# Mixing by three bf16 products in place of one float32 product in the cross-attention of a two-layer gated block

### Which function is being tuned?

```python
def _L1_xattn_ref(query, key_value, Wq, bq, Wk, bk, Wv, bv, Wo, bo):
    Q = query @ Wq.T + bq
    K = key_value @ Wk.T + bk
    V = key_value @ Wv.T + bv
    Q = Q.reshape(B, S, NUM_HEADS, HEAD_DIM).transpose(0, 2, 1, 3)
    K = K.reshape(B, T, NUM_HEADS, HEAD_DIM).transpose(0, 2, 1, 3)
    V = V.reshape(B, T, NUM_HEADS, HEAD_DIM).transpose(0, 2, 1, 3)
    scores = jnp.einsum('bhsd,bhtd->bhst', Q, K) * scale
    attn = jax.nn.softmax(scores, axis=-1)
    ctx = jnp.einsum('bhst,bhtd->bhsd', attn, V)
    ctx = ctx.transpose(0, 2, 1, 3).reshape(B, S, D_MODEL)
    return ctx @ Wo.T + bo
...
x = x + jnp.tanh(g_xattn[1]) * _L1_xattn_ref(_layernorm(x, axis=-1), ctx_2048, ...)
```

### What does the change do?

Values are stored as two bf16 parts (upper and rest), and the product with the exponentials becomes three bf16 products. The upper part of an exponential is the upper half of its float32 word, read in place; the rest is a subtraction over 128x1024 elements in each step, on GpSimd for quarters 0, 1 and 2 of a head and on VectorE for quarter 3. A step of mixing then has six bf16 matmuls, alternating between the halves of the array, where there were two float32 ones. In the context phase the second half of a value row is a subtraction of full width on VectorE, and ScalarE copies at full width. Values are loaded in two transfers for each group of four heads where there was one, and the buffer of the spread reciprocal sums lies over the values.

```diff
--- before.py
+++ after.py
@@ -102,10 +102,6 @@
 
             return s - AFTER_TERN if 0 <= s - AFTER_TERN < 2 * NW else None
 
-        def value_row(s):
-
-            return ost[:, s % OR, :, :].rearrange("p r n -> p (r n)").bitcast(F32)
-
         with nc.Block() as block:
             @block.gpsimd
             def _(pool):
@@ -135,7 +131,8 @@
                         sp.dma_start(keys_v[q:q + 1, k].rearrange("o p r t -> p (o r) t"),
                                      ost[:, s % OR, :, :]).then_inc(stored[s % OR], 16)
                     else:
-                        sp.dma_start(values_v[q:q + 1, k].rearrange("o p n -> p (o n)"), value_row(s)).then_inc(stored[s % OR], 16)
+                        sp.dma_start(values_v[q:q + 1, k].rearrange("o p n -> p (o n)"),
+                                     ost[:, s % OR, :, :].rearrange("p r n -> p (r n)")).then_inc(stored[s % OR], 16)
 
                 def load_weights(i):
                     if i >= 3:
@@ -184,6 +181,11 @@
                 t = (j + 6) * QD + u if isinstance(j, int) and j < 2 else (j - 2) * QD + u
                 return ctxN(t)[:, 0, :], ctxN(t)[:, 1, :]
 
+            def value_halves(s):
+
+                v = ost[:, s % OR, :, :].rearrange("p r n -> p (r n)").rearrange("p (g r n) -> p g r n", r=2, n=P)
+                return v[:, :, 0, :], v[:, :, 1, :]
+
             def copy_view(j, u):
 
                 if j == 0:
@@ -217,7 +219,7 @@
                         nc.scalar.activation(ost[:, s % OR, 0, :], psG[:, k, :], ACT.Identity,
                                              bias=bias[:, k:k + 1]).then_inc(hi_out, 1)
                     else:
-                        nc.scalar.copy(value_row(s)[:, 0:D // 2], psG[:, k, 0:D // 2]).then_inc(hi_out, 1)
+                        nc.scalar.copy(value_halves(s)[0], psG[:, k, :].rearrange("p (g n) -> p g n", n=P)).then_inc(hi_out, 1)
 
                 def w_copy(h):
                     act.wait_ge(w_xposed, h + 1)
@@ -279,7 +281,9 @@
                         nc.vector.scalar_tensor_tensor(ost[:, s % OR, 1, :], psG[:, k, :], bias[:, k:k + 1],
                                                        ost[:, s % OR, 0, :], ALU.add, ALU.subtract).then_inc(lo_out, 1)
                     else:
-                        nc.vector.tensor_copy(value_row(s)[:, D // 2:], psG[:, k, D // 2:]).then_inc(lo_out, 1)
+                        hi, lo = value_halves(s)
+                        nc.vector.tensor_tensor(lo, psG[:, k, :].rearrange("p (g n) -> p g n", n=P), hi,
+                                                ALU.subtract).then_inc(lo_out, 1)
 
                 def ternary(i):
 
@@ -1224,7 +1228,7 @@
 
 
 HG = 4
-KV_LOADS = 7
+KV_LOADS = 8
 
 
 def load_keys_values(sp, b, g, keys_dram, values_dram, kst, vst, kv_loaded):
@@ -1236,7 +1240,9 @@
         for n in range(2):
             sp.dma_start(kst[i * HD:(i + 1) * HD, g, :, n * 512:(n + 1) * 512],
                          k_v[bb, g, n, r].rearrange("o d h t -> d (o h) t")).then_inc(kv_loaded[g], 16)
-    sp.dma_start(vst[:, g, :, 0:P], v_v[bb, g].rearrange("o p c n -> p (o c) n")).then_inc(kv_loaded[g], 16)
+    for r in range(2):
+        sp.dma_start(vst[:, g, :, r * VW * HG:r * VW * HG + P],
+                     v_v[bb, g].rearrange("o p c (r n) -> p (o c) r n", r=2)[:, :, r, :]).then_inc(kv_loaded[g], 16)
 
 
 def load_queries(sp, b, g, queries_dram, qst, loaded):
@@ -1330,9 +1336,11 @@
                         deviations(b)
                     pool.wait_ge(rstd_ready, b + 1)
                     nc.gpsimd.memset(kst[3 * HD:, b, :, :], 1.0).then_inc(ones_set, 1)
-                    pool.wait_ge(ones_set, 2 * b + 1)
-                    nc.gpsimd.memset(vst[:, b, :, P:], 1.0).then_inc(ones_set, 1)
-                    pool.wait_ge(ones_set, 2 * b + 2)
+                    pool.wait_ge(ones_set, 3 * b + 1)
+                    nc.gpsimd.memset(vst[:, b, :, P:P + HG], 1.0).then_inc(ones_set, 1)
+                    pool.wait_ge(ones_set, 3 * b + 2)
+                    nc.gpsimd.memset(vst[:, b, :, VW * HG + P:2 * VW * HG], 0.0).then_inc(ones_set, 1)
+                    pool.wait_ge(ones_set, 3 * b + 3)
 
             @block.sync
             def _(sp):
@@ -1513,6 +1521,7 @@
     TC = T // P
     AHEAD, MAXAHEAD = 4, 7
     RING = 8
+    LO_ON_POOL = (0, 1, 2)
     SIDE = P // 2
     NLD = 3
     mixed_v = mixed_dram.rearrange("b r (h d) s -> b h r d s", h=NH)
@@ -1522,7 +1531,7 @@
         sb = lambda name, shape, dt: c.enter_context(nc.sbuf_tensor(name, shape, dt))
         sem = lambda name: c.enter_context(nc.semaphore(name))
         e32 = sb("t_e32", [P, RING, 2, S], F32)
-        spread = sb("t_spread", [P, PRE, KC, S], F32)
+        low = sb("t_low", [P, RING, 2, S], BF16)
         nmax = sb("t_nmax", [P, 2, G, 4], F32)
         nrest = sb("t_nrest", [P, G, 4], F32)
         nparts = sb("t_nparts", [P, P // (4 * G), G, 4], BF16)
@@ -1533,6 +1542,8 @@
         bparts = o.pre[0:1, 1, 1, :, :].rearrange("p c s -> p (c s)").bitcast(BF16)[:, 0:3 * D].rearrange(
             "p (r n) -> p r n", r=3)
         bo_split = sem("t_bo_split")
+        spread = vst[:, :, :, :].rearrange("p g c n -> p (g c n)").bitcast(F32)[:, 0:PRE * KC * S].rearrange(
+            "p (b c s) -> p b c s", b=PRE, c=KC)
         psM = c.enter_context(nc.psum_tensor("t_psM", [P, 2, 2, 512], F32))
         psE = c.enter_context(nc.psum_tensor("t_psE", [P, 2, S], F32))
         psO = c.enter_context(nc.psum_tensor("t_psO", [P, 2, S], F32))
@@ -1542,13 +1553,29 @@
         n1_done, nrest_done, n2_done, n3_done = (sem("t_n1_done"), sem("t_nrest_done"), sem("t_n2_done"), sem("t_n3_done"))
         n_xposed, n_copied = sem("t_n_xposed"), sem("t_n_copied")
         scored, expd = sem("t_scored"), sem("t_expd")
+        lo_dve, lo_pool = sem("t_lo_dve"), sem("t_lo_pool")
         mixed, mix_cleared, sums_added = sem("t_mixed"), sem("t_mix_cleared"), sem("t_sums_added")
         copied_out = sem("t_copied_out")
         stored = [sem(f"t_stored{i}") for i in range(2)]
 
+        def upto(quarters, head, u):
+
+            return head * len(quarters) + sum(q <= u for q in quarters)
+
+        LO_ON_DVE = tuple(u for u in range(4) if u not in LO_ON_POOL)
+
+        def wait_lo(eng, head, u):
+            pool = u in LO_ON_POOL
+            eng.wait_ge(lo_pool if pool else lo_dve, upto(LO_ON_POOL if pool else LO_ON_DVE, head, u))
+
         def slot(h, u):
 
             return (h * 4 + u) % RING
+
+        def upper(h, u):
+
+            return e32[:, slot(h, u), :, :].rearrange("p i s -> p (i s)").bitcast(BF16).rearrange(
+                "p (i s w) -> p i s w", i=2, w=2)[:, :, :, 1]
 
         def ahead(b, h, u, n):
 
@@ -1635,6 +1662,7 @@
                     if h in (10, 13):
                         b = (h - 10) // 3
                         sp.wait_ge(o.rsums_stored, 16)
+                        sp.wait_ge(mixed, ((LAST * NH) + G * (b + 2)) * 4 + RING)
                         load_rsums(sp, b, spread[:, b, :, :], o.rsum_dram, o.rsum_loaded[b])
 
                 def batch(b):
@@ -1669,6 +1697,16 @@
 
             @block.gpsimd
             def _(pool):
+                def halves(b, h, u):
+                    head = b * NH + h
+                    if u in LO_ON_POOL:
+                        before = upto(LO_ON_DVE, head, u)
+                        if not (isinstance(before, int) and before == 0):
+                            pool.wait_ge(lo_dve, before)
+                        pool.wait_ge(expd, head * 8 + 2 * u + 2)
+                        nc.gpsimd.tensor_tensor(low[:, slot(h, u), :, :], e32[:, slot(h, u), :, :], upper(h, u),
+                                                ALU.subtract).then_inc(lo_pool, 1)
+
                 def max_parts(b, g):
 
                     k = b * G + g
@@ -1690,8 +1728,13 @@
                 nc.gpsimd.memset(o.bones[:, :], 1.0).then_inc(o.bones_set, 1)
                 pool.wait_ge(zeros_set, 1)
                 max_parts(0, 0)
+                for n in range(AHEAD):
+                    halves(*ahead(0, 0, 0, n))
                 def batch(b):
                     for _, h, u in steps(b):
+                        b2, h2, u2 = ahead(b, h, u, AHEAD)
+                        if within(b2, h2):
+                            halves(b2, h2, u2)
                         if due := group_at(b, h, u, SPLIT_AT):
                             max_parts(*due)
                 for b in range(B):
@@ -1746,11 +1789,23 @@
                                             banks_of(place_of_max(b, m)).rearrange("p a t -> p (a t)"),
                                             AX_X, ALU.max, negate=True).then_inc(maxed, 1)
 
+                def halves(b, h, u):
+                    head = b * NH + h
+                    if u in LO_ON_DVE:
+                        dve.wait_ge(expd, head * 8 + 2 * u + 2)
+                        nc.vector.tensor_tensor(low[:, slot(h, u), :, :], e32[:, slot(h, u), :, :], upper(h, u),
```

(37 more changed lines are left out.)

### Where does the old version spend its time?

One profiled execution on the slowest core, in us unless ns is written; L12 is line 12 of the kernel. 1 busy time (PEld: TensorE's weight loads), 2 busy tenths in 40 slices (PEclk: granted clock), 3 DMA queues, 4 the chain that ended last, 5 costly groups with the idle time before them and its releaser, 6 DMA issues. The chain is left out here.

```text
span 1669.0 us, 25647 instructions
## 1 busy us (share of the span) xinstructions
PE 1440.0 (86%) x9499; PEld 752.9 (45%) x9575; DVE 1094.4 (66%) x1425; ACT 944.5 (57%) x1440; POOL 155.0 (9%) x207
## 2 busy tenths in 40 slices
PE   4988996999942794879999999999976799999996
PEld 3545553555422452323444444443332666666663
DVE  4777856578773696748767777777377676655551
ACT  5777743445432684424777777776722776655551
POOL 0222210000053005300000000000020000000000
PEclk9999998999965895877999999999998799999998
DMA  6788861000028438320342334244382786666640
GB/s 227 229 275 275 262 214 45 1 1 1 1 92 329 137 121 215 95 77 8 69 95 71 93 70 93 68 96 129 76 263 85 253 277 208 216 202 220 225 147 27
DMA packets 146028, 233.15 MB, mean 140 GB/s; under 512 B 13372, under 2 KB 63551, under 8 KB 144776
## 3 DMA queue, kind: packets, MB, share of 16 engines
q1 hardware_dynamic: 140424, 206.60, 40.4%
q0 software_dynamic: 5504, 25.20, 4.2%
HBM read 169.62 MB, written 55.65 MB: 135 GB/s over the span
## 5 line engine op out<-in xcount | busy, mean ns | idle before, releaser
L1745 DVE TENSOR_REDUCE t_nmax<-t_psM 128x1 f32<-128x1024 f32 x256 | 312.0, 1224 | 118.6 <-PE t_psM L1806 118.1
L1707 ACT ACTIVATE t_e<-t_psE 128x512 f32<-128x512 f32 x512 | 277.9, 595 | 129.4 <-PE t_psE L1828 122.2
L1841 PE MATMUL t_psO<-t_e,vst 128*33 128x512 f32 x1024 | 261.9, 592 | 0.0
L2300 PE MATMUL e_psG<-late_flat,e_w1p 128*128 (+1 forms) x1536 | 171.0, 274 | 15.0 <-DVE e_hT L2244 10.1
L1806 PE MATMUL t_psM<-kst,qst 96*64 96x512 bf16 x1024 | 165.7, 406 | 11.8 <-DVE t_psO L1749 5.8
L2300 PEld LDWEIGHTS e_psG<-late_flat,e_w1p 128*128 128x128 bf16 x1536 | 150.6, 98 | 35.7 <-issue 8.2
L2315 PE MATMUL e_psO<-e_w2p,e_hT 128*128 128x512 bf16 x752 | 164.9, 379 | 0.8
L1828 PE MATMUL t_psE<-qst,kst 99*64 99x512 bf16 x1024 | 156.8, 382 | 0.6
L1806 PEld LDWEIGHTS t_psM<-kst,qst 96*64 96x64 bf16 x1024 | 55.7, 113 | 164.2 <-issue 138.0
L2315 PEld LDWEIGHTS e_psO<-e_w2p,e_hT 128*128 128x128 bf16 x768 | 75.2, 98 | 88.9
L1841 PEld LDWEIGHTS t_psO<-t_e,vst 128*33 128x33 f32 x1024 | 71.9, 138 | 44.7 <-issue 2.0
(11 more groups left out here) (257 smaller groups left out, 2060.4 us busy)
## 6 DMA issues: line engine op xcount, KB each, us to landing
piece<-in_L_ffn_w SPq DMA_DIRECT2D x32, 1024.0 KB, 13.8
xres<-in_L_ffn_w SPq DMA_DIRECT2D x32, 1024.0 KB, 14.7
wT<-ternary POOLq DMA_DIRECT2D x8, 1536.0 KB, 20.6
kst<-keys SPq DMA_DIRECT2D x96, 128.0 KB, 3.6
c_rows<-in_ctx SPq DMA_DIRECT2D x8, 1024.0 KB, 9.1
xres<-in_L_ffn_wg SPq DMA_DIRECT2D x8, 1024.0 KB, 6.1
xres<-in_L_ffn_wu SPq DMA_DIRECT2D x8, 1024.0 KB, 6.4
xres<-in_L_ffn_wd SPq DMA_DIRECT2D x8, 1024.0 KB, 7.4
```

Source lines behind the costliest of these rows:

```text
L1707: nc.scalar.activation(e32[:, slot(h, u), i, :], psE[:, i, :], ACT.Exp, scale=SC).then_inc(expd, 1)
L1745: nc.vector.tensor_reduce(nmax[:, h // G % 2, h % G, u:u + 1], banks_of(place_of_max(b, m)).rearrange("p a t -> p (a t)"), AX_X, ALU.max, ...
L1841: last = nc.tensor.matmul(psO[i * SIDE:i * SIDE + VW, h % 2, :], v, e32[:, slot(h, u), i, :], start=u == 0, stop=u == 3)
L2300: last = nc.tensor.matmul(psG[:, g % 4, i, :], w1p[:, ra, k, f:f + P], xeT[:, rb * KC + k, ee, :].rearrange("p o s -> p (o s)"), start=(n ...
```

### How fast was the old version?

| | |
|---|---|
| time, median of 3 (lowest to highest) | 1667.39 us (1660.81 to 1670.71) |
| profiled execution | 1670.71 us, span 1669.0 us |
| busy over the span | PE 1440.0 us (86%), DVE 1094.4 us (66%), ACT 944.5 us (57%), POOL 155.0 us (9%) |
| 30 to 280 us, context phase (250 us) | PE 220.92, DVE 178.85, ACT 158.76, POOL 46.57 us busy; granted clock 0.98 |
| 820 to 1160 us, attention phase (340 us) | PE 338.38, DVE 243.03, ACT 238.87, POOL 10.32 us busy; granted clock 1.00 |

### Did it help?

The kernel now needs 1.4% more time.

The kernel takes 1691.28 us (median; 1686.87 to 1693.01) against 1668.97 us before in the same comparison: a ratio of 1.0139 with a 95% interval of 1.0100 to 1.0179, so about 1.4% slower. The profiled execution took 1685.53 us, its span is 1683.8 us.

The account below looks back on a forecast made before the run. The prediction took GpSimd's subtractions to bound attention: 1.87 us a step against 1.73 before, so 256 times 0.14, or 36 us more, despite TensorE's shorter step. It forecast 1704 us, range 1640 to 1760.

Parts of the forecast that it names:

- Direction: slower: Whole kernel: slower than before the change, chance 0.68, against 0.24 for faster and 0.08 for within 0.5%.
- TensorE's gain: Attention steps: six bf16 matmuls take about 0.65 us, cutting TensorE's step to 1.51 us, 56 us over 256 steps.
- GpSimd as the bound: Attention phase: three subtractions of some 2.35 us plus extras make 7.5 us in four steps, 1.87 a step against 1.73.
- VectorE's share: Attention phase: four maxima of 1.22 us and one subtraction of 1.23 us make 6.1 us in four steps, 1.53 each.
- a meeting of the two engines' subtractions: Attention phase: where VectorE's and GpSimd's subtractions meet on a shared way to memory, the loss is more still; no size given.
- The value evictions: Context phase: the wider evictions of values add 1 to 2 us, inside slack.
- The rival of the prediction: Attention phase: GpSimd takes 1.8 us or less with bf16 operands, steps about 1.55 us, kernel about 1622 us; faster: 0.24.

### Why was the prediction right in its direction, and which steps of it failed?

**Main cause.** The change takes time off TensorE, but fills VectorE, which then sets the pace, because VectorE's two-input subtraction does not run while a subtraction of GpSimd is under way. VectorE's subtraction of 128x1024 elements takes 1.23 us alone and a median of 1.95 us in the kernel after. Replaced by a one-input maximum of the same length at the same place, which leaves the rest parts of that quarter at zero, it took at most 1.22 us, and the kernel fell from 1691.3 to 1655.8 us, 0.56% faster than before the change (interval 0.37% to 0.75%). That step alone is the difference between a kernel that is slower by 1.4% and one that is a little faster. Whether the second input or the wider output makes the subtraction wait, that run does not separate.

The Trainium skill, page "SBUF — State Buffer", section "SBUF: two separate sides", calls the pair of ports that VectorE and GpSimd share an exclusive lock, held for the whole instruction, and names VectorE operations with two SBUF inputs or in a two-port mode as those that need it. The traces agree: VectorE's subtraction ended 1.09 us after the end of the GpSimd instruction it met, at two different delays (1.96 and 2.81 us in all), the maxima from PSUM kept their 1.22 us, and a one-input cast of 1x512 elements grew from 404 to 1365 ns.

**Direction: slower.** Right. The forecast was 1704 us, 35 more; the measured difference is 22 us. The mechanism behind the number was another, so the direction is in part luck: with GpSimd's measured pace, TensorE's step of some 1.55 us would have set the sum, and the forecast would have been faster.

**TensorE's gain.** Forecast: the six bf16 matmuls take 0.65 us where the float32 mixing took 0.87, and a step falls from 1.73 to 1.51 us, worth 56 us. With the subtractions left out (one execution) the six took 0.66 us, but the step was 1.56 us, since the second scores then wait for ScalarE, and the attention phase took 398.6 us where it had taken 436.8: 38 us are there to be had, not 56. The matmuls were priced right; the wait for ScalarE was left out.

**GpSimd as the bound.** Forecast: 2.35 us for one subtraction, from a float32 operation of 2048 elements at 4.52 us, and so 1.87 us a step. This is the step that failed. One takes 1.89 us; three and a quarter of the maxima's split are about 6.0 us a head, under the 6.9 that a head took before. GpSimd's pace does not bind the kernel after: TensorE waited for it only 7.4 us in matmuls. It binds only with all four quarters on GpSimd: 1733 us.

**VectorE's share.** Forecast: 1.53 us a step, close to TensorE's. Alone it would be that. The prediction said that a meeting of the two engines' subtractions would cost more, and gave that no price; it is the term that sets the pace. VectorE needs 4.71 us for four maxima and 1.96 for the stretched subtraction, 6.75 us a head with the gaps, against 6.92 before. So in steady state four heads take 27.92 us where they took 27.96, and all of TensorE's gain is used up. With the one-input maximum they took 26.23.

**The value evictions.** Forecast: 1 to 2 us for the wider ones of the context phase, inside slack. VectorE's 32 took 0.69 us each where they took 0.42, and ScalarE's 0.58 where they took 0.37, in sum 8.5 and 6.8 us of work. No cost of that in time shows: the first scores of the attention phase start at 737 us before and anywhere from 728 to 738 us in the five profiled kernels that have the wider evictions.

**Where the 22 us are.** In the stretches outside of the steady pace; the whole phase is 20.9 us longer in the profiles. Three heads take 10.6, 10.5 and 10.4 us where they took 7.0 and 7.2, which is 10 us. A fourth, in which VectorE also does other work of the batches, takes 11.7 where it took 8.7. In each of them TensorE stood for 2.3 to 4.1 us, because VectorE had not yet freed the buffer of a maximum, and then TensorE's granted clock fell from 1.00 to 0.50, from 2.4 to 1.2 GHz (0.50 from 783 to 786 us, for one). Before the change it was 1.00 in the whole phase. In the three heads GpSimd's subtraction began 0.25 to 0.56 us ahead of VectorE's, which then took 2.4 to 2.7 us. Two of the three lie among or right behind five small operations with which VectorE splits a bias, each stretched; that these bring them about is argued and not shown. With the one-input maximum the five were stretched as well, and the heads around them took 7.1 to 7.6 us.

At the end of the phase there are no maxima left, and VectorE's subtraction waits 1.2 us on GpSimd's each time. There a head takes 6.4 to 6.9 us (5.67 before), and the last one 7.2 (3.4 before), in sum 8 us more.

What the clock costs can be read from the kernel in which GpSimd does not wait for VectorE's subtraction (1712.5 us). There TensorE stood 13 times for 2.3 to 2.6 us, and 12 times the clock fell to 0.50 after it. The head without the fall took 9.16 us, those with the same wait and the fall 10.8, so a fall costs 1.6 us. By that price the five falls in the kernel after (the four long heads and the last head) are some 8 of the 20.9 us, an estimate. The prediction had neither the standing nor the clock.

Behind the phase, VectorE's last subtraction, at 1216.0 us, pushes back the quotients that the next phase reads: TensorE stands 10.6 us before that phase's first matmul, where it stood 7.5, and 7.5 again without subtractions. Against that, the profile after reaches the first mixing matmul 9 us sooner than the one before, which is within the spread of executions (728 to 738 us above).

**A smaller cost, argued from the traces and not isolated.** In all kernels here one head in four takes longer than the others, and with subtractions on GpSimd by more: 7.58 against 6.76 us after, and 7.57 against 6.22 with the one-input maximum, where it is 7.19 against 6.92 before and 6.61 against 6.23 without subtractions. It is the head in which the transposed maxima use one of the two PSUM buffers. With the subtractions TensorE waits 1.02 us for VectorE there, and VectorE then 0.72 us for TensorE. Over 16 such heads what is added to the 0.3 to 0.4 us that it costs without them is some 7 us in the kernel after and some 15 with the one-input maximum, an estimate from these differences.

**The rival of the prediction,** GpSimd quick enough for 1622 us. GpSimd was nearly that quick, 1.89 us against the 1.8 that was asked, and the time still did not fall: the rival had left the meeting of the two engines out as well. With VectorE's subtraction out of GpSimd's way the time was 1655.8 us, and 1632.2 (one execution) without any subtraction, so 1622 was too low in any case.

### What carries over to other kernels?

Before giving GpSimd elementwise work beside VectorE, look at which of VectorE's operations would meet it. Here the two-input subtraction and the small one-input cast waited for what was left of the GpSimd instruction they met, and the maxima, over PSUM or over one SBUF operand, did not. Price each meeting as one chain of the two instructions, and not as two engines side by side.

When an engine off the critical path has 0.5 us of slack in a step of 1.7, price the small jobs that it does now and then too: once the slack is gone, they can stop the engine that was the bound. Where that engine is TensorE, look at its granted clock behind every such stop; here a stop of 2.6 us cost another 1.6 us by the clock.

### What did the runs show of the hardware that was not expected?

- The order of arrival decides, with no sharing in between: VectorE's 1.23 us subtraction took 1.23 us when it began 0.04 us before GpSimd's, which then took 2.94 us for 1.89, and 2.81 us when it began 0.17 us after it. In each of the 52 meetings of the kernel after in which GpSimd came first, VectorE's ended 1.08 to 1.09 us after GpSimd's. The wait shows as a longer instruction and not as idle time.
- A wait of GpSimd for VectorE's subtraction, which makes GpSimd idle for 1.16 us a head, saved 21 us over letting them meet freely (1691.3 against 1712.5 us). Without it TensorE stood and lost its clock in one head of four; with it, in four heads and at the end.
- TensorE's granted clock fell to half after stops of 2.3 to 2.6 us 12 times of 13 in one kernel, at 1.6 us each; a stop of 1.02 us in one head of four left it at 1.00 in the kernel after.
- GpSimd's subtraction of a bf16 operand with a stride of two from a float32 one, into bf16, took 1.89 us for 1024 elements; float32 operands alone took 4.52 us for 2048, and half of that is 2.26.
